# A graph-attention kernel: the products of the second pair of heads made on GpSimd

## The edit

The three product instructions of each of the second pair's eight parts are issued on GpSimd and no longer on VectorE. Their results lie in `stage` (second and fourth part) or in `x_res` (the six others) instead of in `flat`. Two parts are made ahead of the ninth adjacency load, six behind the sixteenth and ahead of all loads of the next chunk; each but the first two waits until a former part's high and low rows are made. The first load of x goes behind the sixteen stores of value rows, and the residual of pass 0 is added at group 16 of pass 1 instead of 12. ScalarE makes the high rows of a part behind the compare of the group before it. At groups 9, 15, 21 and 27 of pass 0 VectorE makes two compares instead of one.

```diff
     def dve_share(k, g):
         if k == 0:
-            return 2 if g < EARLY else 1
+            return 2 if g < EARLY or g in (9, 15, 21, 27) else 1
...
+        def prods(r):
+            if PARTS[r][1] == 0:
+                return prods_first[:, parts_of(0).index(r) % 2]
+            home = stage_raw[:] if parts_of(1).index(r) in (1, 3) else x_res[:].rearrange("p j f -> p (j f)")
+            return home[:, 0:2 * PX].rearrange("p (k x w) -> p k x w", k=2, w=W)
...
+        def make_products(engine, r):
+            _, s, a, b = PARTS[r]
+            hs = slice(s * HP, (s + 1) * HP)
+            n = (b - a) * HP
+            engine.tensor_scalar(prods(r)[:, :, 0:n, FO].rearrange("p k (t h) -> p k t h", h=HP),
+                                 pq_exp[:, :, a:b, hs], HI_SCALE * LO, None, ALU.mult)
+            for i in range(2):
+                engine.tensor_tensor(
+                    prods(r)[:, i, 0:n, 0:FO].rearrange("p (t h) w -> p t h w", h=HP),
+                    feat[:, a:b, s * HP * FO:(s + 1) * HP * FO].rearrange("p t (h w) -> p t h w", h=HP),
+                    pq_exp[:, i, a:b, hs].unsqueeze(3).to_broadcast([P, b - a, HP, FO]),
+                    ALU.mult).then_inc(products_ready[s], 1)
...
             load_scores(1)
-            load_x(0)
             for r in range(2, NP):
...
                 sp.wait_ge(vals_stored, 16 * (r - 1))
+            load_x(0)
...
+            def other_products(q):
+                others = parts_of(1)
+                p = {1: None, 2: 0, 3: 1, 4: 2}.get(q, q - 1) if q else None
+                if p is not None:
+                    pool.wait_ge(highs_ready, others[p] + 1)
+                    pool.wait_ge(lows_ready, 2 * others[p] + 2)
+                make_products(nc.gpsimd, others[q])
...
             for u in range(UPC):
+                if u == AHEAD:
+                    pool.wait_ge(exps_ready, 1)
+                    other_products(0)
+                    other_products(1)
                 if u >= AHEAD:
                     pool.wait_ge(masks_ready, UNIT * (u - AHEAD) + 1)
                 load_adj(0, u)
+            for q in range(2, len(parts_of(1))):
+                other_products(q)
...
             for i in range(EARLY, NG * NPS):
                 compare(i // NG, i % NG)
-                for r in range(NPE, NP - 1):
-                    if PARTS[r][0] == i:
-                        high_parts(r + 1)
+                for r in range(NPE + 1, NP):
+                    if PARTS[r][0] - 1 == i:
+                        high_parts(r)
...
-                if g == 12:
+                if g == (12 if k else 16):
                     dve.wait_ge(xres_loaded, 16 * (c + 1))
                     dve.wait_ge(divided, k + 1)
                     add_residual(k, js).then_inc(y_ready, 1)
...
             for r in range(NPE):
                 low_parts(r)
-                products(r + 2)
+                products_after(r)
                 and_adj(r)
```

More of the change, by code:

```diff
@@ L113, in splits_before, with parts_of @@
         return sum(split(n // NG, n % NG) for n in range(i))
+    def parts_of(s):
+        return [r for r in range(NP) if PARTS[r][1] == s]
     def part_of(s, n):
@@ L161, in gat_kernel @@
         flat16 = flat_raw[:].bitcast(U16).rearrange("p (r h t m) -> p r h t m", r=RZ, h=HP, t=G)
-        prods = flat_raw[:, 0:4 * PX].rearrange("p (b k x w) -> p b k x w", b=2, k=2, w=W)
+        prods_first = flat_raw[:, 0:4 * PX].rearrange("p (b k x w) -> p b k x w", b=2, k=2, w=W)
         adj_raw = sb("adj8", [P, NT, MC // 4], F32)
@@ L249, in gat_kernel @@
         flat_w_ready = sem("flat_w_ready")
-        products_ready = sem("products_ready")
+        products_ready = [sem("first_products_ready"), sem("other_products_ready")]
         highs_ready = sem("highs_ready")
@@ L284, in gat_kernel, with products_made @@
         out_b = out.rearrange("(b p) f -> p b f", p=P)
+        def products_made(r):
+            s = PARTS[r][1]
+            return products_ready[s], 2 * parts_of(s).index(r) + 2
+        def make_products(engine, r):
[10 more added lines that the diff above has]
+                    ALU.mult).then_inc(products_ready[s], 1)
         def target_blocks(c):
@@ L407, in _ @@
                     if c == 1:
-                        pool.wait_ge(products_ready, 2 * part_of(1, u * UNIT * G) + 2)
+                        pool.wait_ge(*products_made(part_of(1, u * UNIT * G)))
                     pool.wait_ge(slot_free, NG * (2 * c - 1) + 3 * u + UNIT)
@@ L422, in high_parts @@
                 xs = slice(a * HP, b * HP)
-                act.wait_ge(products_ready, 2 * r + 2)
+                act.wait_ge(*products_made(r))
                 if s:
@@ L429, in high_parts @@
                 nc.scalar.activation(
-                    vals_b[:, xs, :, 0:W].rearrange("p x k w -> p k x w"), prods[:, r % 2, :, 0:(b - a) * HP],
+                    vals_b[:, xs, :, 0:W].rearrange("p x k w -> p k x w"), prods(r)[:, :, 0:(b - a) * HP],
                     ACT.Copy, scale=1.0 / LO).then_inc(highs_ready, 1)
@@ L436, in copy_all_lows @@
                     act.wait_ge(y_ready, k)
+                else:
+                    act.wait_ge(lows_ready, 2 * parts_of(1)[3] + 2)
                 for n in range(len(pairs(k))):
@@ L595, in _, with products, products_after @@
                                     ALU.min).then_inc(flat_args_ready, 1)
[L598 to L612, removed]
+            def products(q):
+                firsts = parts_of(0)
+                if q >= 2:
+                    dve.wait_ge(highs_ready, firsts[q - 2] + 1)
+                    dve.wait_ge(lows_ready, 2 * firsts[q - 2] + 2)
+                make_products(nc.vector, firsts[q])
+            def products_after(r):
+                if PARTS[r][1] == 0 and parts_of(0).index(r) + 2 < len(parts_of(0)):
+                    products(parts_of(0).index(r) + 2)
             def low_parts(r):
@@ L616, in low_parts @@
                 xs = slice(a * HP, b * HP)
-                dve.wait_ge(products_ready, 2 * r + 2)
+                dve.wait_ge(*products_made(r))
                 dve.wait_ge(highs_ready, r + 1)
@@ L620, in low_parts @@
                     nc.vector.scalar_tensor_tensor(out=vals_x[:, xs, o + W:o + VQ], in0=vals_x[:, xs, o:o + W],
-                                                   scalar=-LO, in1=prods[:, r % 2, i, 0:(b - a) * HP],
+                                                   scalar=-LO, in1=prods(r)[:, i, 0:(b - a) * HP],
                                                    op0=ALU.mult, op1=ALU.add).then_inc(lows_ready, 1)
@@ L777, in _ @@
                         low_parts(r)
-                        if r + 2 < NP:
-                            products(r + 2)
+                        products_after(r)
                 xor_adj(i - 2)
```

## The computation

```python
h_prime = (x @ weight.T).reshape(n, 4, 32)
alpha_src = jnp.sum(h_prime * att_src, axis=-1)
alpha_dst = jnp.sum(h_prime * att_dst, axis=-1)
C = alpha_src[None, :, :] + alpha_dst[:, None, :]
adj_t = adj.T[..., None]
tau = adj_t * jnp.exp(jnp.maximum(0.2 * C, C))
att_weights = tau / jnp.sum(tau, axis=1, keepdims=True)
z = jnp.einsum('mnh,nhf->mhf', adj_t * att_weights, h_prime)
out = layernorm(x + z.reshape(n, 128) + bias)
```

## Where the time went without the edit

| what | us |
|---|---|
| time, median of 3 (lowest, highest) | 1425.3 (1423.83, 1428.93) |
| the profiled execution: time, span | 1426.4, 1424.6 |
| TensorE busy / its weight loads | 1360.8 (96%) / 1351.8 (95%) |
| VectorE busy | 1362.9 (96%) |
| ScalarE busy | 1367.5 (96%) |
| GpSimd busy | 134.9 (9%) |

### Profiler output for the unedited kernel

How to read it: one execution, slowest core, us unless ns; L and a number is a source line. 1 busy time by engine, 2 the same in 40 slices (tenths; PEclk the granted TensorE clock), 3 DMA queues, 4 the chain that set the end, 5 groups by cost and what they waited for, 6 DMA issues and landing times.

```text
span 1424.6 us, 59092 instructions
## 1 busy us (share of the span) xinstructions
PE 1360.8 (96%) x27550; PEld 1351.8 (95%) x27550; DVE 1362.9 (96%) x1700; ACT 1367.5 (96%) x1240; POOL 134.9 (9%) x136
## 2 busy tenths in 40 slices
PE   6877999999999999999999999999999999999996
PEld 5877999999989999999999999999999999999996
DVE  6999989999999999999999999999999999899997
ACT  4899999999999999999999999999999999999995
POOL 1100110200001100101000002000002000012000
PEclk9999999999999999999999999999999999999999
DMA  9994999458779358899268889278888276785200
GB/s 194 179 195 126 168 135 157 91 128 80 67 98 136 88 126 84 70 124 121 79 144 73 73 124 128 67 147 72 104 100 127 71 125 57 91 128 103 81 3 17
DMA packets 91069, 152.50 MB, mean 107 GB/s; under 512 B 3772, under 2 KB 78152, under 8 KB 90824
## 3 DMA queue, kind: packets, MB, share of 16 engines
q0 software_dynamic: 59136, 67.12, 53.4%
q1 hardware_dynamic: 31376, 80.75, 16.3%
q10 hardware_dynamic: 312, 0.86, 0.2%
HBM read 332.73 MB, written 17.31 MB: 246 GB/s over the span
## 4 chain that ended last, share of the span: by engine, by line
PE 55%; ACT 38%; DVE 4%; issue 2%; DMA 1%; SPq 0%; POOLq 0%; DVEq 0%; POOL 0%; ACTq 0%
ACT masks_raw L452 37%; PE psum L865 35%; PE psum L869 13%; PE psum L874 7%; DVE masks_raw L524 1%; DVE masks_raw L650 1%; ACT vals L429 1%; DVE flat L608 0%; DMA drow<-first_dst_scores_dram 0%; DMA vals<-in_xT_dram 0%; ACT stage L460 0%; PE psum L834 0%; DMA first_dst_scores_dram<-drow 0%; DVE x_res L713 0%; DVE stage L672 0%
## 5 line engine op out<-in xcount | busy, mean ns | idle before, releaser
L865 PE MATMUL psum<-vals,masks_raw 128*128 128x132 f16 (+1 forms) x16384 | 1337.2, 213 | 43.1 <-DVE masks_raw L650 29.9
L452 ACT ACTIVATE masks_raw<-drow,s_steep 128x1280 fp8e4<-128x1280 f32 (+2 forms) x1139 | 1327.1, 1260 | 27.4 <-DMA drow<-first_dst_scores_dram 17.9
L865 PEld LDWEIGHTS psum<-vals,masks_raw 128*128 128x128 fp8e4 x16384 | 1180.9, 96 | 49.9 <-issue 26.9
L869 PE MATMUL psum<-vals,adj 128*128 128x132 f16 x5376 | 960.6, 221 | 0.9 <-issue 0.9
L650 DVE TENSOR_TENSOR masks_raw<-masks_raw,adj 128x2560 uint16<-128x2560 uint16 (+2 forms) x448 | 612.6, 1368 | 9.6 <-issue 9.6
L524 DVE TENSOR_SCALAR masks_raw<-drow,s_neg 128x1280 fp8e4<-128x1280 f32 (+2 forms) x653 | 523.4, 827 | 15.1 <-PE psum L874 13.4
L869 PEld LDWEIGHTS psum<-vals,adj 128*128 128x128 fp8e4 x5376 | 517.5, 96 | 0.3 <-issue 0.3
L874 PE MATMUL psum<-vals,flat 128*128 128x66 f16 x3712 | 234.8, 192 | 1.7 <-issue 1.7
L874 PEld LDWEIGHTS psum<-vals,flat 128*128 128x128 fp8e4 x3712 | 225.2, 96 | 2.3 <-issue 2.2
L388 POOL DMA_DIRECT2D adj<-in_adj_dram x112 | 92.7, 829 | 1158.8 <-PE psum L874 902.4
L874 PE MATMUL psum<-vals,adj 128*128 128x66 f16 x1920 | 190.7, 192 | 0.0
(11 more groups left out here) (63 smaller groups left out, 142.4 us busy)
## 6 DMA issues: line engine op xcount, KB each, us to landing
adj<-in_adj_dram POOLq DMA_DIRECT2D x80, 640.0 KB, 11.0
vals<-vals_dram SPq DMA_DIRECT2D x48, 792.0 KB, 4.9
drow<-dst_scores_dram SPq DMA_DIRECT2D x10, 1280.0 KB, 11.0
vals_dram<-vals SPq DMA_DIRECT2D x16, 792.0 KB, 7.1
adj<-in_adj_dram POOLq DMA_DIRECT2D x16, 512.0 KB, 8.8
adj<-in_adj_dram POOLq DMA_DIRECT2D x16, 384.0 KB, 25.6
vals<-in_xT_dram SPq DMA_DIRECT2D x8, 512.0 KB, 7.3
x_res<-in_x_dram SPq DMA_DIRECT2D x5, 640.0 KB, 10.7
```

Source lines behind the costliest of these rows:

```text
L452: last = nc.scalar.activation(masks[:, i % RING, h, t, 0:width(k)], d[:, h], ACT.Sigmoid, scale=STEEP, bias=s_steep[:, n, hh:hh + 1], satu ...
L865: nc.tensor.matmul(psum[:, bank, o:o + w], masks[:, i % RING, h, t, js], vals[:, n, h, 0:w], start=n == 0 and o == 0, stop=False, skip_gro ...
L869: return nc.tensor.matmul(o, adj8[:, n, js], vals[:, n, :, VA:VT], start=False, stop=n == NT - 1, skip_group_check=True)
```

## On the chip

Slower: a run takes 1.2% more time than it did.

The changed kernel took 1443.69 us (median of 4 runs, 1442.23 to 1445.3) beside 1425.55 us of the kernel before in the same comparison: ratio of the times 1.0125, 95% interval 1.0103 to 1.0146. It is slower by 1.25%, about 18 us.

The account below looks back on a forecast made before the run. VectorE and ScalarE were taken to bound pass 0, TensorE nearly everything after. From 1425.3 us, 4 won in pass 0, 2 lost to late x and 1 to slow GpSimd gave about 1424 us, range 1417 to 1435.

Parts of the forecast that it names:

- Pass 0 is not bound by TensorE: Pass 0: TensorE busy only 14.73 of 20 us because masks come late; VectorE (19.86) and ScalarE (20.00) are full.
- what is won or lost before TensorE is full stays: From pass 0 onward: time won there is kept, since TensorE, busy without a gap from 140 us, bounds what follows.
- x comes late: Pass 1, group 16: x, loaded behind the last store's landing, makes VectorE wait some 6 us; 1 to 3 reach TensorE.
- the ring of masks: Pass 1: masks held ready, with time saved on products, cover most of VectorE's 6 us wait for x.
- the saved time: Time saved on products, which with the ring of masks was to cover most of the 6 us wait in pass 1.
- VectorE is relieved by 5 to 6 us: Pass 0: six parts' large products leave VectorE, about 7.7 us; four compares of about 0.5 us each come to it.
- ScalarE by 3.4 us and stays full: Pass 0: ScalarE loses four compares of 0.84 us, 3.4 us, and stays full; pass 0 can end 3 to 5 us earlier.
- the last three parts: GpSimd's sixth to eighth parts: each made in some 7 us before ScalarE needs it; 1 us allowed for slow GpSimd.
- The strongest way to a slower end: GpSimd takes 10 us or more a part or blocks VectorE; ScalarE waits, masks lag: about 1436 us; no separate chance given.

## Afterwards

### Why the prediction was wrong

Forecast were 1424 us and most likely no change beyond 0.5%; measured were 1443.7 us, 1.25% slower, outside the range of 1417 to 1435. The main cause is the late load of x: VectorE stood 13.0 us for it in pass 1 (the second pair of heads), TensorE then 11.2 us, and another 1.8 us was lost at half clock. With the addition of x moved from group 16 to group 28 of pass 1, and nothing else altered, the kernel took 1432.1 us. The second cause is that GpSimd's products hold VectorE up: with these operations cut to a thirty-second of their width as well, the kernel took 1422.7 us, below the 1427.0 us of the kernel before. With the products back on VectorE and x added at group 28, it took 1428.6 us.

- *Pass 0 is not bound by TensorE, and what is won or lost before TensorE is full stays.* Right in the main. At the end of pass 1 TensorE was 17.8 us behind the kernel before, and the medians differ by 18.1 us; the two profiled executions ended 15.6 us apart, so the later passes moved the difference by some 2 us.
- *x comes late, VectorE waits some 6 us, the ring of masks and the saved time cover most, 1 to 3 us reach TensorE.* This step failed, and it carries most of the error: 13.0 us reached TensorE. The mechanism was named; its size was wrong in every term. The chain from the last store's issue is 8.7 us until it has landed and 15.7 us for x, 24.4 us; a wait of 6 us behind group 16, which VectorE reached at about 160 us in the trace before, left room for only some 17 from 148.7. The trace before could have said so: its stores landed in 7.1 us by the median and its own load of x in 15.6 us, and 148.7 + 7.1 + 15.6 = 171.4 us is 11 us behind group 16. The last store was itself issued at 153.6 instead of 148.7 us. And the ring, six groups of masks, covered 3.8 us (VectorE's last AND ended at 165.0, TensorE ran dry at 168.8), while no time had been saved. With the load issued 9.1 us earlier, ahead of the last store, the wait fell to 3.8 us and the time to 1435.2 us; with the products back on VectorE the wait was still 12.2 us and the time 1439.5 us.
- *VectorE is relieved by 5 to 6 us, ScalarE by 3.4 us and stays full, so pass 0 (the first pair of heads) ends 3 to 5 us earlier.* This step failed too: the sum put GpSimd's price to VectorE at nothing (it stood only in the way to a slower end), and pass 0 ended 2.7 us later. The products did leave VectorE, 1.29 us a part, but each part on GpSimd lengthened VectorE's instructions by 1.68 us. From TensorE's first mask product to the copies that end pass 0 went 84.1 us instead of 84.9: 0.8 us won. ScalarE did not stay full; it stood 3.07 us before these copies. The count was off as well: before, seven and not six of the second pair's eight parts had their products in pass 0 (the last at 115.67 us), so 9.0 us left VectorE there and not 7.7. With GpSimd's operations cut to a thirty-second of their width, pass 0 ended 3.4 us earlier than before, inside the forecast.
- *Not in the prediction: the start.* The first two parts run on GpSimd while VectorE makes the masks on which TensorE's first mask product waits. That product came 3.5 us later (42.95 us against 39.47). With GpSimd's operations cut to a thirty-second, it came at 39.44 us.
- *GpSimd is slow beside a busy VectorE, so the last three parts are tight; 1 us allowed.* The 1 us did not arise. The fear came from an operation on 128x6 elements that took 4.32 us, read as the price to GpSimd, where VectorE's instructions beside it had kept their length. GpSimd's whole part took 3.4 us beside a busy VectorE, and ScalarE never waited for one in pass 1. The price fell on VectorE.
- *The strongest way to a slower end: GpSimd holds VectorE up for as long as it runs, ScalarE then stands before the last three parts, 1436 us.* The first half of this happened, and it is the smaller cause: with nobody waiting for x the kernel took 1432.1 us, 5.2 us above the kernel before. The second half did not: ScalarE found the last three parts' products made.

### What to carry to other kernels

A load that waits for another transfer starts when that one has landed: add the landing of the one (8.7 us here) and of the other (15.7 us), which the trace before the change may already hold, and only then compare with the moment of use and with what the buffers hold. Work given to GpSimd may not be taken off VectorE if it runs beside VectorE's operations on SBUF, as the 1.68 us added for 1.29 saved show here: price it as time added to VectorE's stream, and compare that with the time saved there. Most of all keep it away from the stretch ahead of the first result on which the main engine waits.

### What the runs showed of the hardware

- GpSimd's product on 128x512 float32 elements took 1.10 us near the start (2.20 for two) and 1.44 us beside VectorE's stream; each lengthened one VectorE instruction by 0.80 to 0.86 us, whether compare or AND. On 128x16 elements it took 0.28 us at best and 0.63 us in the middle of pass 0, where the compare kept its 0.61 us and the AND took 0.98 instead of 0.95 us. The Trainium skill, in "GPSIMD Engine Reference", section "3.1 Elementwise — side-by-side cycle accounting", has about 2.6 cycles per element; with the 1.2 GHz of its section "1. Specifications" that is an estimate of 1.1 us for 512 elements. The 1.10 us agrees, though the 0.28 us for 16 elements leaves only 1.65 ns for each further element.
- The plain load of x, 384 KB, needed 15.5 to 15.7 us to land in all eight kernels, whether it was issued at 36.5 us or between 153 and 164 us; the DMA share in these stretches was 1.06 or more. The sixteen stores of the changed kernel landed in 5.5 us by the median, the last of them in 8.7 us. Why the load takes that long, no run here shows.
- After standing for 11.15 us TensorE ran about 3.7 us at a granted clock of 0.50, 1.8 us lost on top of the wait.
